# Low part of the down weights of experts 3 to 7 on VectorE instead of GpSimd, in a top-1 mixture of experts

## The edit

The low part of the down weights of experts 3 to 7 is made by VectorE, in two instructions for an expert, in its turn for expert j = 1 to 5 (for expert j+2), between `turned_x3` and `finish`. GpSimd no longer makes it; it still does for experts 0 to 2 and for surplus turns. A new semaphore `v_ld` counts what VectorE made, and SyncE and TensorE wait for the one that holds for the expert.

```diff
-        p_lg, p_ld = sem("p_lg"), sem("p_ld")
+        p_lg, p_ld, v_ld = sem("p_lg"), sem("p_ld"), sem("v_ld")
...
+        def low_d_done(eng, j):
+
+            if SPLIT <= j < E:
+                eng.wait_ge(v_ld, j - SPLIT + 1)
+            else:
+                eng.wait_ge(p_ld, j + 1 if j < SPLIT else j - (E - SPLIT) + 1)
+
...
                     sp.wait_ge(a_hd, j if j < SPLIT else j - 1)
-                    sp.wait_ge(p_ld, j if j < SPLIT else j - 1)
+                    low_d_done(sp, (j if j < SPLIT else j - 1) - 1)
...
                 if SPLIT <= j + AHEAD < E:
                     low_gu(j + AHEAD, 1)
-                    low_d(j + AHEAD, 1)
                 if j:
                     scatter(j - 1)
...
             def down(j, n_tokens):
-                pe.wait_ge(p_ld, j + 1)
+                low_d_done(pe, j)
...
+            def low_d(j):
+
+                dve.wait_ge(a_hd, j + 1)
+                raw = raw_d[:, room_d(j)]
+                for c in range(0, CI, CI // 2):
+                    some = slice(c, c + CI // 2)
+                    ins = dve.tensor_tensor(wd[:, j % SPLIT, some, 1, :], raw[:, some, :],
+                                            wd[:, j % SPLIT, some, 0, :].bitcast(F32), ALU.subtract)
+                ins.then_inc(v_ld, 1)
+
...
                 if j + 1 < E:
                     turned_x3(j + 1, n_next)
+                if j and SPLIT <= j + AHEAD < E:
+                    low_d(j + AHEAD)
                 finish(j, n_tokens)
...
                 dve.wait_ge(p_more, 1)
-                dve.wait_ge(p_ld, E)
+                dve.wait_ge(p_ld, SPLIT)
+                dve.wait_ge(v_ld, E - SPLIT)
                 dve.wait_ge(a_hd, E)
```

## What the kernel has to compute

```python
x = x + tanh(g_xattn[0]) * xattn(layernorm(x), ctx, ...)      # x: 8 x 256 x 256, ctx: 8 x 120 x 256
# then a mixture of experts with S*B = 2048 tokens, H = 256, I = 704, E = 8
def ffn(hidden_states, router_w, gate_w, up_w, down_w):
    router_logits = jnp.einsum('sbh,eh->sbe', hidden_states, router_w)
    routing_indices = jnp.argmax(router_logits, axis=-1)
    out = jnp.zeros_like(hidden_states)
    for e in range(E):
        mask = (routing_indices == e)[..., None]
        xe = jnp.where(mask, hidden_states, 0.0)
        g = jnp.einsum('sbh,ih->sbi', xe, gate_w[e])
        u = jnp.einsum('sbh,ih->sbi', xe, up_w[e])
        ye = jnp.einsum('sbi,hi->sbh', jax.nn.silu(g) * u, down_w[e])
        out = out + jnp.where(mask, ye, 0.0)
    return out
x = x + tanh(g_ffn[0]) * ffn(layernorm(x), ...)
```

## The kernel as it stood

| | |
|---|---|
| time, median of 3 runs | 213.82 us (213.01 to 213.95) |
| the profiled execution's span | 217.2 us |
| TensorE busy | 190.9 us, 88% |
| VectorE busy | 112.6 us, 52% |
| ScalarE busy | 116.1 us, 53% |
| GpSimd busy | 134.8 us, 62% |
| L537, GpSimd, low part of the down weights, all 8 experts | 28.6 us in 12 instructions |
| L528, GpSimd, low part of the gate and up weights | 52.8 us in 28 instructions |
| chain that ended last | 76% on TensorE: L1147 (gate and up) 30%, L1180 (down) 19% |
| TensorE's waits before L1147, from 85 us on, until L1471 of VectorE | 4.9 us in 3, the longest 2.6 us |
| TensorE's idle time before the products that start at 171.3 us | 1.9 us |
| DMA, whole span | 28.98 MB, mean 133 GB/s |

### One profiled run, no edit

The page is one execution under the profiler, slowest core; times in us unless marked ns, Lnnn a source line. Parts: engine busy times, 40 slices in busy tenths (PEclk is TensorE's granted clock), DMA queues, the critical chain, the costliest instruction groups (busy, mean ns, idle before and its releaser), DMA issues.

```text
span 217.2 us, 4417 instructions
## 1 busy us (share of the span) xinstructions
PE 190.9 (88%) x1365; PEld 173.5 (80%) x1365; DVE 112.6 (52%) x362; ACT 116.1 (53%) x260; POOL 134.8 (62%) x140
## 2 busy tenths in 40 slices
PE   7899999996869697949999998699899699999980
PEld 3566899985668287949999997699799699899970
DVE  2588899976347413623654651551572552563640
ACT  1377778765137123636973984653796740641510
POOL 3002717959354589834998988998987996203111
PEclk9999999998558757997999999799999879999996
DMA  6999451394530126940095185067001101100001
GB/s 180 342 373 394 178 194 49 88 349 172 185 132 0 40 75 177 368 129 0 5 325 187 28 291 200 14 251 255 20 3 65 50 3 67 34 3 27 28 6 49
DMA packets 11710, 28.98 MB, mean 133 GB/s; under 512 B 1928, under 2 KB 8537, under 8 KB 10646
## 3 DMA queue, kind: packets, MB, share of 16 engines
q1 hardware_dynamic: 6320, 20.20, 26.8%
q0 software_dynamic: 1920, 4.53, 6.5%
q10 hardware_dynamic: 3430, 3.74, 4.9%
HBM read 24.26 MB, written 4.52 MB: 132 GB/s over the span
## 4 chain that ended last, share of the span: by engine, by line
PE 76%; DVE 7%; issue 4%; ACT 4%; DMA 4%; another core or an unknown queue 2%; ACTq 1%; POOL 0%; DVEq 0%; POOLq 0%
PE ps L1147 30%; PE ps L1180 19%; PE ps L1008 4%; DMA both<-in_ctxT 4%; PE ps L1029 3%; PE ps L947 3%; PE ps L988 3%; PE ps L977 3%; PE ps L1018 2%; PE ps L1113 2%; PE ps L1098 2%; PE ps L968 2%; PE ps L1125 1%; DVE ps L1460 1%
## 5 line engine op out<-in xcount | busy, mean ns | idle before, releaser
L1147 PE MATMUL ps<-xhT,wgu 128*128 128x256 f32 (+2 forms) x528 | 74.1, 301 | 7.5 <-DVE hT L1471 4.9
L1147 PEld LDWEIGHTS ps<-xhT,wgu 128*128 128x128 f32 x528 | 71.3, 200 | 9.7 <-DVE hT L1471 5.6
L528 POOL TENSOR_TENSOR wgu<-raw_gu,wgu 128x352 fp32r<-128x352 f32 (+1 forms) x28 | 52.8, 1917 | 14.4 <-ACT wgu L728 14.3
L1180 PE MATMUL ps<-wd,hT 128*128 128x256 f32 (+1 forms) x340 | 44.1, 289 | 3.0 <-DVE hT L1469 3.0
L1180 PEld LDWEIGHTS ps<-wd,hT 128*128 128x128 f32 (+1 forms) x340 | 42.3, 187 | 3.5 <-DVE hT L1469 3.4
L1460 DVE TENSOR_TENSOR ps<-V,ps 128x336 f32<-128x336 f32 x40 | 20.4, 511 | 33.8 <-PE ps L1147 24.0
L587 POOL DMA_INDIRECT out<-xin,table x20 | 19.6, 982 | 26.8 <-DVE xin L1482 23.3
L537 POOL TENSOR_TENSOR wd<-both,wd 128x512 fp32r<-128x512 f32 (+1 forms) x12 | 28.6, 2396 | 2.3 <-ACT wd L728 2.3
L839 ACT ACTIVATE V<-ps 128x336 f32<-128x336 f32 x40 | 17.9, 448 | 19.8 <-PE ps L1147 19.5
L578 POOL DMA_INDIRECT xin<-x_rows,table x20 | 19.5, 977 | 9.9 <-issue 5.6
L728 ACT ACTIVATE wgu<-raw_gu 128x704 fp32r<-128x704 f32 (+2 forms) x34 | 24.0, 771 | 1.2 <-issue 1.2
(11 more groups left out here) (148 smaller groups left out, 248.2 us busy)
## 6 DMA issues: line engine op xcount, KB each, us to landing
raw_gu<-in_Wgu SPq DMA_DIRECT2D x8, 1408.0 KB, 8.6
both<-in_Wd SPq DMA_DIRECT2D x8, 640.0 KB, 4.3
x_rows<-x ACTq DMA_DIRECT2D x8, 256.0 KB, 3.5
xin<-in_x SPq DMA_DIRECT2D x7, 256.0 KB, 9.5
both<-in_WdL SPq DMA_DIRECT2D x16, 64.0 KB, 4.3
both<-in_ctxT ACTq DMA_DIRECT2D x2, 480.0 KB, 8.4
xin<-x_rows,table POOLq DMA_INDIRECT x20, 3.0
out<-xin,table POOLq DMA_INDIRECT x20
```

The lines of the kernel that those rows point to most:

```text
L528: pool.tensor_tensor(lo[where], raw[where], hi[where].bitcast(F32), ALU.subtract)
L1147: last = pe.matmul(ps[:, bank, 0:n], weights(j, w_part, c, i, kind), xhT[:, j % 2, x_part, c, 0:n], start=(c == 0 and (w_part, x_part) == ...
L1180: last = pe.matmul(y_of(j, k), hT[:, h_part, some], wd[:, j % SPLIT, i, w_part, :], start=(s == 0 and n == 0 and (k % 2 == 0 or j == E - 1 ...
```

## On the chip

Change in run time: -4.2%.

| | before | after |
|---|---|---|
| time, median of 4 runs | 213.41 us (211.28 to 213.95) | 208.20 us (203.56 to 212.01) |
| ratio | | 0.958, 95% interval 0.946 to 0.970 |
| the profiled execution's span | 217.2 us | 202.6 us |

By this ratio the change makes the kernel 4.2% faster. Two runs of the changed kernel took 203.6 and 204.4 us and the other two 212.0 us each, and the ratio compares the two short ones with all four of the kernel before, while the medians of all runs are 2.4% apart. The profiled execution of the changed kernel is the run of 204.4 us. So the two profiled spans, 14.6 us apart, are one draw each and are not to be read as the gain.

What follows compares the result with a forecast made beforehand. TensorE, 88% busy, was taken to bound the expert loop. A third of 7.5 us of halts and half clock saved, less VectorE's cost, gave 2.5 - 0.5 = 2.0 us gain: 211.8 us, range 208.0 to 215.0.

Steps and rivals of the forecast that it cites:

- The removed 17.5 us of GpSimd: Five low-part pieces of the down weights leaving GpSimd, 3.5 us each, claimed to be off the chain that ended last.
- VectorE takes 1.9 us per expert: Two 768-column subtractions of 0.95 us each, claimed to fit 2.46 us of idle time ahead of the closing addition.
- The forecast cost of 0.5 us in all: VectorE's added subtractions, counted as 0 to 0.2 us per expert on the path.
- The indirect DMAs near the start of experts 3 and 5: Scatters and gathers followed by halts of 2.6 and 1.9 us; claimed that gathers go out some 7 us earlier.
- Instructions arrive late behind that traffic: Reading of the halt until 136.38 us in expert 3: instructions late behind scatter, gather, a down-weight load and an instruction load.
- Of 7.5 us only a third stays: Halts 2.6 + 1.9 us plus 1.5 us each for half clock; a third kept, as down-weight loads likely bring new halts.

## Looking back

### Why the kernel got faster, and why the forecast of 1% fell short

**The main cause.** The kernel went from 213.4 to 208.2 us because GpSimd's indirect DMAs moved out of the gate and up products of experts 3 and 5, where they had halted TensorE for 2.6 and 1.9 us and the half clock behind each halt had cost more. GpSimd issues the scatter of one expert and the gather of a later one as a burst of four to six indirect DMAs, about 1.3 us apart. While such a burst is under way, the semaphore updates that TensorE sends when a product is done arrive late: in expert 3 of the kernel before none came for 4.3 us and then four within 0.23 us. VectorE and ScalarE wait for them, and TensorE halts 2.6 us in its turn. The change frees GpSimd of 3.5 us per expert, and the bursts go out earlier. Before, that of 127.6 to 135.0 us lay in the first half of expert 3 (from 129.1 us) and that of 162.8 to 168.9 us in that of expert 5 (from 164.4 us). After, they lie at 116.2 to 124.3 us, ahead of most of expert 3 (from 122.7 us), and at 146.3 to 152.4 us, ahead of expert 5 (from 153.6 us). There TensorE is at the end of gate and up or in the down products, where little waits for each single update. Holds of 2.1 and 1.5 us are left in experts 6 and 7, at a cost of 0.3 us of TensorE's time.

**What shows it.** With GpSimd's 3.5 us filled by idle subtractions the changed kernel took 213.9 us, a ratio of 1.001 (0.987 to 1.015) to the kernel before, and the bunches of updates were back. That is not yet proof of the place, as GpSimd was also busier. Without seven of the scatters the kernel before took 204.2 us, where it took 215.4 us with them, and the holds of experts 6 and 7 were gone. On a changed kernel with one width in TensorE's code, which took 204.2 us, a mere wait on GpSimd that sent the bursts into the gate and up products of experts 2 to 6 brought 215.6 us, with no work added. That is 11 us more, measured on two chips, on which the medians of the kernel before were 217.0 and 214.7 us. Of it TensorE's waits for VectorE's low part make 8.4 us by the trace, where there were none. Both runs with later bursts also slowed VectorE's moved subtraction, from 9.5 us in all to 14.4 and 20.7 us, as it then ran beside GpSimd's. The traces speak against that as the cause of the halts, since ahead of the halts VectorE had first stood idle for 2.5 to 4.0 us, while the indirect DMAs were under way; no run leaves the slowing out. So the place of the bursts can account for the whole of the 5 us between the medians of the two kernels.

**Step by step.**

- *The removed 17.5 us of GpSimd aren't on the path that ended last.* Right: their worth was in the bursts behind them. With nobody making this low part the ratio to the kernel before was 0.951 (0.931 to 0.971), with VectorE making it, on the same chip, 0.968 (0.951 to 0.986).
- *VectorE takes 1.9 us per expert, and it fits into idle time.* Right: 1.82 us for the two instructions, with 1.69 us of idle time left behind them at the end of expert 2. It rests on a condition that the forecast doesn't name: in the change the ten instructions, 9.5 us in all, never ran beside a subtraction of GpSimd. Where they did, in the two runs with later bursts, single ones took up to 3.51 and 3.97 us instead of 0.95 us. The forecast cost of 0.5 us in all is below what the runs can resolve.
- *The indirect DMAs near the start of experts 3 and 5 halt TensorE, and the change moves them away, by some 7 us.* Right in the main; against the starts of experts 3 and 5 they are issued 5.0 and 5.7 us earlier. The halts of 2.6 us in expert 3 and 1.9 us in expert 5 are gone, and TensorE's waits for VectorE's low part of the hidden values in gate and up fell from 4.9 to 0.3 us.
- *Instructions arrive late behind that traffic, as VectorE and TensorE both stand still until 136.38 us in expert 3.* Wrong, and the trace before already spoke against it. Of the two only VectorE stood still from 132.2 to 136.4 us; TensorE worked until 134.9 us and halted then, until 137.5 us. With one width in TensorE's code its 16 KB instruction loads fell from 20 to 11, none was near the halt in expert 3, and VectorE still stood for 2.98 and 1.54 us there. The Trainium skill ("Runtime: NRT & Kernel Launch", section "Instruction fetch mechanics") says that a taken branch out of the pages at hand forces a fetch before execution goes on. The traces show loads of instructions, fewer once the branches are gone, but the holds here don't follow them: with that edit they still came with the indirect DMAs, in each of experts 1 to 7.
- *Of 7.5 us only a third stays, as down-weight loads meet the starts of the experts and halt them anew.* This is the step that failed. The one load that falls on a start did move there: that of the down weights of expert 6 was issued 1.6 us ahead of expert 3 before, and 0.9 us behind its start after. No new halt of that size came of it: in the profile after, experts 3 and 5, for which the 7.5 us were reckoned, are shorter by 2.9 and 3.9 us, 6.8 us in all, and expert 4, which the sum left out, by another 1.3 us. That is 8.1 us, the whole sum and not a third. The discount rested on the wrong reading: had late instructions been the cause, any heavy load would have done harm. Issued from 123.6 to 125.1 us, this load did next to none: TensorE was idle for 0.7 us in two pieces, its first product was done 2.7 us after the start of expert 3 (2.1 us before), and the updates came every 0.92 us from 125.4 us on.
- *The time.* Forecast were 211.8 us and a gain of 1%; measured were 208.2 us and 4.2%. The time lies in the stated range of 208 to 215 us, but at its lower end. The gain is three to four times the forecast one: the change run again gave 3.2%, and the pair of kernels with one width in TensorE's code, the one with the change and the other without it, 2.8% (204.2 against 210.2 us, with no overlap of their four runs each).

**The clock.** After each of the two long halts the granted clock was 0.5 for 3.4 us, the lower of its levels, 1.2 GHz, and such a stretch does, as an estimate from half of 3.4 us, 1.7 us of work less. The two stretches account for 3.4 of the 8.1 us; after, there is none in experts 3 to 7.

**What is chance.** 5.6 us of the 14.6 us between the profiled spans come from expert 0, before any changed instruction runs. In the kernel before the granted clock was 0.5 from 83.9 to 87.3 us, and the last products of gate and up fell into the burst of indirect DMAs; in the changed kernel the clock stayed at 1.0, and they were done 0.3 us before its first packet. As the profiled execution of the changed kernel is one of the two short runs behind the 4.2%, part of these 4.2% can be this chance. The changed kernel, run again, took 18.4 us in expert 0 like the kernel before, and still 17.8 and 14.9 us in experts 3 and 5, where the kernel before took 21.0 and 18.9 us.

**What stays open.** By what way the indirect DMAs hold the updates. With an eighth of the scattered rows and the same 1920 packets the longest gap between updates in expert 7 stayed at 1.46 us (1.49 us before), so the bytes are out. The traces show that neither half of a burst, issuing or packets, need hold them alone. In expert 2 of the changed kernel updates came every 0.70 us from 111.3 to 113.4 us, while the packets of four indirect DMAs ran until 113.5 us that GpSimd had issued by 109.2 us; and again from 116.2 to 118.4 us, while GpSimd issued the next ones and no packet ran yet (the first came at 120.9 us). In the holds of experts 3, 5, 6 and 7 of the kernel before issuing and packets overlapped, and the first update came 0.8 to 1.3 us after the last issuing instruction had ended. Nor does every overlap hold: run again, the changed kernel had both from 189.4 to 191.3 us in expert 7, and its updates were at most 0.1 us late. The Trainium skill ("DMA: Bandwidth & Descriptors", section "SWDGE vs HWDGE vs iDMA") says that GpSimd writes its descriptors to rings in SBUF; no run here shows whether that write is what is in the way.

### What to carry to other kernels

An engine with idle time can still set the pace by when it issues its DMAs: look at what follows the work that you take from it, and at what the other engines do at that moment. Put GpSimd's indirect DMAs where few semaphore updates are waited for. When a wait ends with several updates within 0.1 us of each other, the sender was done long before; then look for what held the message, and test the place of the suspect with a wait alone, since a wait adds no work. Then look in the trace at what else that wait moved: here it put two subtractions side by side that had run one after the other.

### What the runs showed of the hardware

- TensorE's semaphore updates can be held during a burst of GpSimd's indirect DMAs and then arrive 0.07 to 0.08 us apart, while TensorE goes on with what it has queued; in the kernel before the gaps were 1.5 to 4.3 us.
- The hold doesn't depend on the bytes moved: 2.70 MB instead of 4.53 MB in the same 1920 packets left the gap at 1.46 us (1.49 us before).
- Packets that GpSimd had issued before didn't hold the updates (every 0.70 us beside them), nor did its issuing ahead of the first packet.
- With the same work and the bursts shifted by a wait a kernel of 204.2 us took 215.6 us, on another chip.
- VectorE's float32 subtraction of two SBUF operands, 768 columns in 0.95 us, took up to 3.97 us beside a subtraction of GpSimd, and GpSimd's of 128 columns went from 0.46 to 1.20 us.
